# Dequantisation terms in one VectorE instruction with four buffers, instead of a VectorE compare and a ScalarE product

**Trace summary.** How to read it: one execution, slowest core, us unless ns; L and a number is a source line. 1 busy time by engine, 2 the same in 40 slices (tenths; PEclk the granted TensorE clock), 3 DMA queues, 4 the chain that set the end, 5 groups by cost and what they waited for, 6 DMA issues and landing times.

```text
span 1113.1 us, 21202 instructions
## 1 busy us (share of the span) xinstructions
PE 1042.2 (94%) x7392; PEld 555.7 (50%) x7392; DVE 842.7 (76%) x1607; ACT 513.1 (46%) x833; POOL 602.9 (54%) x518
## 2 busy tenths in 40 slices
PE   0795979999999999999999999999999988999998
PEld 0674435555555555554545555555545444455553
DVE  8997897768696868777686968687776858877764
ACT  6354565463645445454536354454545353222221
POOL 1573557574655647374746556473747463645441
PEclk9998899999999999999999999999999999999999
DMA  3587431322323132213222221323142246342301
GB/s 102 191 299 267 172 77 36 115 53 64 77 72 75 53 83 79 86 33 115 48 67 75 72 75 51 84 78 88 29 119 49 68 127 270 153 152 76 114 39 76
DMA packets 59420, 110.13 MB, mean 99 GB/s; under 512 B 14192, under 2 KB 32752, under 8 KB 59376
## 3 DMA queue, kind: packets, MB, share of 16 engines
q1 hardware_dynamic: 59376, 109.56, 31.3%
HBM read 51.85 MB, written 31.59 MB: 75 GB/s over the span
## 4 chain that ended last, share of the span: by engine, by line
PE 45%; DVE 21%; POOL 15%; issue 12%; ACT 4%; DMA 1%; POOLq 0%; DVEq 0%; ACTq 0%; SPq 0%
PE bank L461 25%; PE bank L684 13%; POOL s_work L1529 9%; PE bank L452 4%; POOL s_work L1538 4%; DVE s_work L1255 3%; DVE s_work L1099 3%; POOL s_work L1533 2%; DVE s_work L1224 2%; ACT s_work L826 2%; DVE s_work L1231 1%; DVE s_weights L1077 1%; DVE s_work L1227 1%; ACT s_work L845 1%; DVE s_work L1104 1%
## 5 line engine op out<-in xcount | busy, mean ns | idle before, releaser
L461 PE MATMUL bank<-s_weights,s_work 128*128 128x512 f16 x3072 | 694.4, 381 | 3.5 <-DVE s_work L1112 2.5
L461 PEld LDWEIGHTS bank<-s_weights,s_work 128*128 128x128 f16 x3072 | 294.2, 98 | 338.5 <-issue 6.7
L1529 POOL TENSOR_TENSOR s_work<-s_work 128x512 f32<-128x512 f32 x240 | 318.0, 1325 | 94.1 <-ACT s_work L845 82.2
L845 ACT ACTIVATE s_work<-s_work 128x512 f32<-128x512 uint16 x256 | 178.7, 716 | 127.9 <-POOL s_work L1529 75.1
L684 PE MATMUL bank<-s_weights 128*128 128x512 f16 x672 | 147.5, 379 | 0.0
L819 ACT ACTIVATE s_work<-s_work 128x512 f32<-128x512 f32 x64 | 40.4, 631 | 158.4 <-POOL s_work L1533 158.4
L1143 DVE SCALAR_TENSOR_TENSOR s_work<-bank,s_work 64x512 f16<-64x512 f32 x64 | 44.1, 689 | 80.4 <-ACT s_work L790 79.9
L684 PEld LDWEIGHTS bank<-s_weights 128*128 128x128 f16 x672 | 65.8, 98 | 76.1
L1533 POOL TENSOR_TENSOR s_work<-s_work 128x512 f32<-128x512 f32 x64 | 66.8, 1044 | 62.4 <-DVE s_work L1227 62.4
L1255 DVE TENSOR_SCALAR s_work<-s_work 128x512 uint16<-128x512 uint16 x256 | 96.6, 437 | 2.2 <-ACT s_work L845 2.1
L1516 POOL TENSOR_TENSOR s_work<-s_work,s_eps 128x1 f32<-128x1 f32 x16 | 5.4, 335 | 151.8 <-DVE s_work L1122 151.8
(11 more groups left out here) (117 smaller groups left out, 1188.5 us busy)
## 6 DMA issues: line engine op xcount, KB each, us to landing
s_work<-h_scratch SPq DMA_DIRECT2D x48, 512.0 KB, 4.0
s_work<-s_work SPq DMA_DIRECT2D x384, 64.0 KB, 2.0
s_work<-in_w_t SPq DMA_DIRECT2D x32, 512.0 KB, 4.8
h_scratch<-s_work SPq DMA_DIRECT2D x32, 512.0 KB, 3.1
out_h<-s_work SPq DMA_DIRECT2D x16, 512.0 KB, 2.6
wf_scratch<-s_work SPq DMA_DIRECT2D x7, 896.0 KB, 6.0
s_weights<-wf_scratch SPq DMA_DIRECT2D x7, 896.0 KB, 11.9
s_work<-in_c_t SPq DMA_DIRECT2D x16, 128.0 KB, 3.3
```

The costliest lines, as they stand in the source:

```text
L461: last = nc.tensor.matmul(bank[:, :], x[:, xp, k], w(k, wp, half), start=(k == 0 and n == 0), stop=(k == KT - 1 and n == 2))
L845: nc.scalar.activation(dq_term[:, v % 2] if v else dq_w, dq_mask[:, v % 4], ACT.Copy, scale=dq_lut[:, v:v + 1]).then_inc(S["dq_termed"], 1)
L1529: Gp.tensor_tensor(dq_w, dq_w, dq_term[:, v % 2], ALU.add).then_inc(S["dq_sum"], 1)
```

**Old kernel.**

| | before |
|---|---|
| time, median of 3 | 1115.27 us |
| profiled execution, own time | 1114.9 us |
| its span in the profile | 1113.1 us |
| TensorE (PE) busy | 1042.2 us, 94% |
| VectorE (DVE) busy | 842.7 us, 76% |
| ScalarE (ACT) busy | 513.1 us, 46% |
| GpSimd (POOL) busy | 602.9 us, 54% |
| masks, DVE L1255 | x256, 96.6 us, mean 437 ns |
| products, ACT L845 | x256, 178.7 us, mean 716 ns |
| sums, POOL L1529 | x240, 318.0 us, mean 1325 ns |

**Task.**

```python
for p in range(bit):                       # bit = 4
    bits = (qweight[p][:, :, None] >> shifts & 1).reshape(O, I32 * 32)
    idx = idx | bits << p
w_l = jnp.take_along_axis(lut, idx, axis=1)
...
h = tok_mixer(x)
h = h + attn(layernorm(h), wq, wk, wv, wo)
h = h + (einsum('bsi,oi->bso', layernorm(h), w_l) + bias)
```

**Patch.** VectorE compares the codes with a value and multiplies the result by the table entry in one instruction, which writes the float32 term into one of four term buffers. The mask buffers and ScalarE's 16 products of a step are gone. VectorE now waits for the sums itself, from term 5 on: term v waits until the sum of term v-4 is done. The unpacked planes move from a mask buffer into term buffer 3. GpSimd's adds stay as they were, apart from the buffer's number. The places in VectorE's order at which the four groups of four stand are those of the masks before.

```diff
-        dq_term = B(F32, 2, HALF)
+        dq_term = B(F32, 4, HALF)
         dq_idx = B(U16, HALF)
-        dq_mask = B(U16, 4, HALF)
-        dq_planes = dq_mask[:, 3].bitcast(I32).rearrange("p (w a) -> p w a", w=WORDS)
+        dq_planes = dq_term[:, 3, 0:WORDS * WORDS].bitcast(I32).rearrange("p (w a) -> p w a", w=WORDS)
...
-                def dq_terms(v0, v1):                      # ScalarE
-
-                    s = u if qkv else t
-                    if v0 == 0:
-                        act.wait_ge(S["lut_loaded"], 16 * s + 16)
-                    for v in range(v0, v1):
-                        act.wait_ge(S["dq_masked"], LUT * s + v + 1)
-                        if v and not (isinstance(s, int) and TERMS * s + v <= 2):
-                            act.wait_ge(S["dq_sum"], TERMS * s + max(v - 2, 0))
-                        nc.scalar.activation(dq_term[:, v % 2] if v else dq_w, dq_mask[:, v % 4], ACT.Copy,
-                                             scale=dq_lut[:, v:v + 1]).then_inc(S["dq_termed"], 1)
... (all calls of dq_terms on ScalarE go)
-                dve.wait_ge(S["dq_termed"], LUT * s)       # in dq_index
...
-                def dq_masks(v0, v1):                      # VectorE
+                def dq_terms(v0, v1):
 
                     s = u if qkv else t
-                    if v0:
-                        dve.wait_ge(S["dq_termed"], LUT * s + v0)
-                    else:
+                    if v0 == 0:
                         dve.wait_ge(S["dq_step"], DQ * (s + 1))
+                        dve.wait_ge(S["lut_loaded"], 16 * s + 16)
                     for v in range(v0, v1):
-                        V.tensor_scalar(dq_mask[:, v % 4], dq_idx, float(v), None, ALU.is_equal).then_inc(S["dq_masked"], 1)
+                        if v > 4:
+                            dve.wait_ge(S["dq_sum"], TERMS * s + v - 4)
+                        V.tensor_scalar(dq_term[:, v % 4] if v else dq_w, dq_idx, float(v), dq_lut[:, v:v + 1], ALU.is_equal,
+                                        ALU.mult).then_inc(S["dq_termed"], 1)
... (dq_masks(a, b) becomes dq_terms(a, b) at every place on VectorE)
-                        Gp.tensor_tensor(dq_w, dq_w, dq_term[:, v % 2], ALU.add).then_inc(S["dq_sum"], 1)
+                        Gp.tensor_tensor(dq_w, dq_w, dq_term[:, v % 4], ALU.add).then_inc(S["dq_sum"], 1)
```

More of the change, by code:

```diff
@@ L215, in build @@
             "q1_ready q2_ready w_mult wt_mult w_ready mixed h0_copied h0_stored_0 h0_stored_1 w_hi w_lo "
-            "h_loaded dq_masked dq_termed dq_sum ln_step var_ready rstd_ready xn_ready xt_pe xt_hi xt_lo "
+            "h_loaded dq_termed dq_sum ln_step var_ready rstd_ready xn_ready xt_pe xt_hi xt_lo "
             "q_pe q_scaled q_rotated qt_pe qt_hi qt_lo q_stacked k_pe k_scaled k_rotated kt_pe kt_hi kt_lo k_stacked "
@@ L876, in body @@
                     values_half(t, 0, G[1])
-                    dq_terms(12, 16)
                     values_half(t, 1, G[2])
@@ L897, in body @@
                     piece_hi(5, 2)
-                    dq_terms(0, 2)
                     piece_hi(5, 3)
-                    dq_terms(2, 4)
                     scale_half(u, 0, G[0], S["q_pe"], S["q_scaled"])
@@ L903, in body @@
                     o_piece_hi(0)
-                    dq_terms(4, 6)
                     o_piece_hi(1)
                     o_piece_hi(2)
-                    dq_terms(6, 7)
                     hi8(q_t, M[0], M[1], S["qt_pe"], S["qt_hi"], 2 * u, 1.0)
                     scale_half(u, 0, G[2], S["k_pe"], S["k_scaled"])
-                    dq_terms(7, 9)
                     scale_half(u, 1, G[0], S["k_pe"], S["k_scaled"])
                     o_piece_hi(3)
-                    dq_terms(9, 11)
                     o_piece_hi(4)
-                    dq_terms(11, 12)
                     values_half(u, 0, G[1])
                     o_piece_hi(5)
-                    dq_terms(12, 13)
                     hi8(k_t, M[2], M[3], S["kt_pe"], S["kt_hi"], 2 * u, 1.0)
-                    dq_terms(13, 14)
                     o_piece_hi(6)
-                    dq_terms(14, 15)
-                    dq_terms(15, 16)
                     o_piece_hi(7)
@@ L940, in body @@
                 exps(2)
-                dq_terms(4, 5)
                 p_hi(1)
                 exps(3)
-                dq_terms(5, 7)
                 act.wait_ge(S["q_stacked"], 16 * 12 * u)
@@ L947, in body @@
                 scale_half(u, 0, G[2], S["k_pe"], S["k_scaled"])
-                dq_terms(7, 8)
                 p_hi(2)
@@ L954, in body @@
                     p_hi(3)
-                    dq_terms(8, 9)
                     o_hi(1)
@@ L958, in body @@
                     hi8(k_t, M[2], M[3], S["kt_pe"], S["kt_hi"], 2 * u, 1.0)
-                    dq_terms(9, 12)
                     return
-                dq_terms(8, 11)
                 p_hi(3)
-                dq_terms(11, 12)
                 o_hi(1)
@@ L1291, in body @@
                 if not qkv:
-                    dq_masks(12, 16)
+                    dq_terms(12, 16)
                     values_half(t, 0, G[1])
@@ L1334, in body @@
                     dq_index(0)
-                    dq_masks(0, 4)
+                    dq_terms(0, 4)
                     pieces_lo(20, 22)
@@ L1339, in body @@
                     norm_b(1)
-                    dq_masks(4, 8)
+                    dq_terms(4, 8)
                     pieces_lo(22, 23)
@@ L1345, in body @@
                     o_piece_lo(1)
-                    dq_masks(8, 12)
+                    dq_terms(8, 12)
                     o_piece_lo(2)
```

**Estimate beforehand.** The prediction took TensorE to bound the attention loop, busy 49.41 of 50 us. Its sum was 1115.3 - 3 (last sums) - 4 (probability conversion) + 2 (VectorE's terms) = about 1110.5 us, range 1105 to 1117 us.

**Effect.** Change in run time: +2.4%.

The kernel after takes 1142.09 us (median of 4 runs, 1141.72 to 1143.15); the kernel before took 1115.15 us beside it (1114.7 to 1115.68). The ratio is 1.0245, with a 95% interval from 1.0232 to 1.0257: about 27 us slower. The profiled execution has a span of 1141.4 us.

The account below looks back on a forecast made before the run.

Parts of the forecast that it names:

- ScalarE's products lay off its path: Attention loop: 178.7 us of ScalarE's products count only where they hold up something TensorE waits for, in three places.
- the gain foreseen from an unblocked ScalarE: Loop: ScalarE's probability conversion no longer stands behind products waiting for GpSimd; 4 us back of TensorE's 8.4 us in waits.
- the price of a term: VectorE's new instruction: 0.45 to 0.6 us a term, 1.8 to 2.4 us for four.
- The step on where it strikes: Loop: first four terms delay second chunk's mask and probability transposes, about 0.3 us every other pass, 2 us lost.
- The slower end named in the forecast: Loop: slow or stalled first four terms delay probability transposes about 1 us in 15 passes; about 1123 us; slower: chance 0.20.
- The step on the first pass: Before the weight transposes: VectorE hands terms over earlier; 3 us back of TensorE's 6.1 us waits, last pass included.

**Why the prediction was wrong.**

The forecast was 1110.5 us in a range of 1105 to 1117 (its own terms add up to 1110.3); the kernel took 1142.09 us, against 1115.15 us before, and the direction was wrong too.

**The main cause.** VectorE makes a step's sixteen terms in four groups of four, and GpSimd adds them up. The new term instruction is quick on its own (0.47 us; four in 1.66 us) but is held until the GpSimd instruction then running has ended. GpSimd's adds run in a row just when VectorE makes terms, as three adds are left over from the group before and the next four are fed by these very terms; so four terms take up to 4.69 us in a pass of the loop. With a second output on the instruction, a form that isn't held (0.74 us each, so slower by itself; waits and adds kept; its terms have other values), the kernel took 1125.01 us; with the terms written and read in rows of uneven number, 500 of 512 columns, which isn't held either, it took 1123.22; with GpSimd starting on four terms only when all four were there it took 1123.45. Each gives back 17 to 19 of the 27 us, and each leaves VectorE's waits for the sums in place. With the adds cut to one column, which leaves out most of the sum, it took 1107.27.

The Trainium skill, "SBUF — State Buffer", section "Who interferes with whom", has this as one port pair that VectorE's two-port modes share with GpSimd: whoever issues first has it for the whole instruction. The trace agrees: terms of 1.48 and 1.49 us ended 0.28 and 0.29 us after the adds beside them.

**What held.** TensorE did bound the loop before (busy 596.10 us of the 600 from 200 us on). That ScalarE's products lay off its path fits the runs, but was not tried alone: every kernel that kept GpSimd's adds at full or nearly full width was slower than the kernel before, with 164 us less work on ScalarE. In the kernel with one-column adds the loop was faster than before (TensorE busy 597.91 us of the same 600), so the gain foreseen from an unblocked ScalarE is possible, but that kernel also does less work on GpSimd.

**The step that failed: the price of a term.** The forecast put four terms at 1.8 to 2.4 us, from a conversion of 0.43 us and a normalisation of 0.93 us. The conversion had no GpSimd work beside it, and the normalisation met the end of one add. Four terms measured 2.45 to 4.69 us in a loop pass and up to 5.72 us in the first. The doubling that the trace of before showed on four masks (0.89 us alone, 1.76 us beside GpSimd) went into the sum as no more than that spread of 0.6 us. It is a wait for each GpSimd instruction that stands in the way, so it grows with the number of adds that run beside the terms, and the change raised that number: ScalarE's products had left gaps in the adds, and masks 8 to 11, mostly in such a gap, took 1.29 us.

**The step on where it strikes.** The forecast charged the delay to terms 0 to 3 and the first probability transposes, and took 4 us back at the later probabilities. The probability transposes' wait rose from 0.6 us only to 4.2 us in all. The loss sat where the gain was expected: terms 8 to 11 stand ahead of the last key rotation and the last part of the probabilities, for which TensorE waited 20.2 us in place of 8.4; the masking behind terms 4 to 7 added 7.5 us. Of the 8.4 us from which the 4 were to come, only about 3.6 us lay in the passes up to 890 us, and the rest in two waits after it. The passes behind the first lost 23.3 us in place of gaining 2. The slower end named in the forecast (a stall beside GpSimd, about 1123 us) had the mechanism, but put it at the first four terms alone.

**The step on the first pass.** 3 us were to come back from TensorE's waits for the last sum, of which the first pass had 4.4 us. That wait did vanish, but VectorE was as full there as TensorE (busy 42.1 and 39.0 us of the 50 from 105 us on, before): its sixteen terms took 14.8 us where the masks took 6.0, and TensorE then waited 7.0 us for VectorE's next input. The second pass began 5.0 us later.

**What stays open.** The three kernels that lift most of the hold are still 8 to 10 us above the kernel before. In the first pass they lose 2.3 to 3.3 us, and 5.2 to 6.4 us from there to the feed-forward. The wait for the last part of the probabilities is gone from 170 to 890 us (12.5 us in the kernel after); what TensorE still waits for there is the masking behind terms 4 to 7, 3.9 to 6.7 us, and the probability transposes, 2.1 to 4.2 us. Their terms cost 2.45 to 2.75 us a group in most places, where four undisturbed quick ones took 1.66 us, and the normalisation still takes 1.72 to 1.75 us beside adds; how the rest divides between these was not tried.

**What to carry to other kernels.**

Before moving work to VectorE, look at what GpSimd does in the same microseconds, and price the instruction from rows with a GpSimd instruction beside them; here it was one wait for each that stood in the way. A relay through a third engine can be worth its cost where it spaces two engines that disturb each other, as ScalarE's products did here; when it goes, gather the consumer's work behind whole groups, which here gave back 19 us with one changed wait. A wait that ends is a gain only if no other engine was about to be late at the same place.

**What the runs showed of the hardware.**

A step of two elements on input and output left the instruction as quick (479 against 476 ns) and as much held (4.70 us for four) as without it. Rows of uneven number (five written, two read) and a second output took it out of the quick form (0.64 to 0.67 us from one start to the next, in place of about 0.40), and both ended the hold: no term took more than 733 and 746 ns. The Trainium skill, "Vector Engine (DVE) Microarchitecture Reference", section 5.1, makes the two-port mode depend on an even count of the outermost rows, or equal odd ones, and not on the step; the strided and the uneven run agree with that.

The hold isn't only VectorE's. Beside the quick terms the add that began at 608.99 us took 1.51 us, where the median add took 1.28 us, and the four adds behind terms 12 to 15 took 5.85 us; beside the form with a second output the same four took 5.30 us.
